# Perceiver layer on one core: keys of each head on 64 partitions of their own, maxima of two heads side by side, rounds of four chunks

**Profiler page.** The page is one execution under the profiler, slowest core; times in us unless marked ns, Lnnn a source line. Parts: engine busy times, 40 slices in busy tenths (PEclk is TensorE's granted clock), DMA queues, the critical chain, the costliest instruction groups (busy, mean ns, idle before and its releaser), DMA issues.

```text
span 175.3 us, 3390 instructions
## 1 busy us (share of the span) xinstructions
PE 166.3 (95%) x1360; PEld 132.8 (76%) x1360; DVE 110.4 (63%) x191; ACT 88.1 (50%) x158; POOL 116.7 (67%) x78
## 2 busy tenths in 40 slices
PE   7699999999999999999999998997988999999993
PEld 7586799976777777777776883376887788888883
DVE  1479497877777777877721449989544644444442
ACT  3276544337575765757767239033164195444430
POOL 1149999329700999999991579986941049999810
DMA  5980069899999997102401820000082297000001
GB/s 164 322 310 0 4 136 193 185 209 226 215 219 267 387 404 247 58 0 62 181 4 32 336 117 2 0 0 0 13 351 118 76 381 263 4 0 0 0 0 34
DMA packets 6436, 24.18 MB, mean 138 GB/s; under 512 B 1298, under 2 KB 1810, under 8 KB 4628
## 3 DMA queue, kind: packets, MB, share of 16 engines
q1 hardware_dynamic: 5876, 22.91, 42.7%
q10 hardware_dynamic: 544, 1.05, 1.8%
HBM read 17.53 MB, written 0.13 MB: 101 GB/s over the span
## 4 chain that ended last, share of the span: by engine, by line
PE 80%; DMA 6%; DVE 4%; POOL 4%; ACT 2%; issue 1%; DVEq 0%; POOLq 0%
PE ps L571 27%; PE ps L644 11%; PE ps L681 10%; PE ps L667 10%; PE ps L854 6%; PE ps L772 4%; DMA ctx_raw<-in_ctxT 3%; PE ps L792 3%; DMA gate_up<-in_wgu 3%; PE ps L653 2%; PE ps L838 2%; POOL gate_up_lo L499 1%; PE ps L717 1%; POOL prod L523 1%; ACT gate_up_hi L361 1%
## 5 line engine op out<-in xcount | busy, mean ns | idle before, releaser
L962 DVE TENSOR_REDUCE part_max<-ps 128x1 f32<-128x1024 f32 x32 | 39.1, 1223 | 13.8 <-PE ps L644 13.8
L352 ACT ACTIVATE probs<-ps 128x512 f32<-128x512 f32 x64 | 34.8, 595 | 17.8 <-PE ps L667 17.7
L499 POOL TENSOR_TENSOR gate_up_lo<-gate_up,gate_up_hi 128x1024 fp32r<-128x1024 f32 x16 | 37.9, 2391 | 4.2 <-ACT gate_up_hi L361 3.9
L504 POOL TENSOR_TENSOR down_lo<-down,down_hi 128x1024 fp32r<-128x1024 f32 x8 | 19.1, 2408 | 10.4 <-DVE th L1144 9.9
L681 PE MATMUL ps<-probs,vals 128*32 128x128 f32 x512 | 20.7, 279 | 0.1
L1143 DVE SCALAR_TENSOR_TENSOR th<-th,ps 128x512 f32<-128x512 f32 x8 | 5.5, 689 | 16.2 <-ACT th L416 16.2
L681 PEld LDWEIGHTS ps<-probs,vals 128*32 128x32 f32 x512 | 12.0, 109 | 4.6 <-ACT probs L352 0.3
L625 PE MATMUL ps<-cs 128*128 128x128 f32 x114 | 14.7, 276 | 0.0
L625 PEld LDWEIGHTS ps<-cs 128*128 128x128 f32 x114 | 13.8, 192 | 0.7 <-issue 0.7
L416 ACT ACTIVATE th<-ps,half_rstd 128x512 f32<-128x512 f32 x8 | 5.5, 690 | 16.0 <-PE ps L571 16.0
L456 POOL TENSOR_SCALAR kstack_b<-mask_u,cs 2x2048 fp32r<-2x2048 uint8 x4 | 8.2, 2060 | 6.6 <-PE ps L571 6.3
(11 more groups left out here) (192 smaller groups left out, 349.2 us busy)
## 6 DMA issues: line engine op xcount, KB each, us to landing
gate_up<-in_wgu SPq DMA_DIRECT2D x8, 1024.0 KB, 6.0
down<-in_wdn SPq DMA_DIRECT2D x8, 512.0 KB, 4.7
kstack_a<-k_hi SPq DMA_DIRECT2D x8, 256.0 KB, 4.4
kstack_b<-k_hi SPq DMA_DIRECT2D x8, 256.0 KB, 5.2
ctx_raw<-in_ctxT ACTq DMA_DIRECT2D x2, 512.0 KB, 6.6
ctx_raw<-in_ctxT SPq DMA_DIRECT2D x2, 512.0 KB, 8.1
kstack_a<-k_lo SPq DMA_DIRECT2D x4, 256.0 KB, 4.8
kstack_b<-k_lo SPq DMA_DIRECT2D x4, 256.0 KB, 4.9
```

The lines of the kernel that those rows point to most:

```text
L352: nc.scalar.activation(probs[:, g % PT, :], ps[:, 4 + g % 2, :], ACT.Exp).then_inc(expd, 1)
L499: nc.gpsimd.tensor_tensor(gu_lo[e][:, kc, :], gu_w[e][:, kc, :], gu_hi[e][:, kc, :].bitcast(F32), ALU.subtract).then_inc(gu_lo_done, 1)
L504: nc.gpsimd.tensor_tensor(dn_lo[e][:], dn_w[e][:], dn_hi[e][:].bitcast(F32), ALU.subtract).then_inc(dn_lo_done, 1)
L962: nc.vector.tensor_reduce(part_max[:, a:a + 1], ps[:, 2 * (a % 2):2 * (a % 2) + 2, :], AX.XY, ALU.max).then_inc(piece_max, 1)
```

**Old kernel.**

| | before |
|---|---|
| median of 3 runs | 176.02 us (175.99 to 177.4) |
| profiled execution, own time | 177.21 us, span 175.3 us |
| TensorE matmul busy | 166.3 us (95%) |
| VectorE / ScalarE / GpSimd busy | 110.4 / 88.1 / 116.7 us |
| granted TensorE clock | 1.00 |
| chain that ended last | PE 80%, DMA 6%, DVE 4%, POOL 4%, ACT 2% |

**Reference program.**

```python
x = x + xattn(layernorm(x), ctx, mask)     # the change acts here
#   q = rms(x) @ wq.T ; k, v = ctx @ wk.T, ctx @ wv.T       16 heads of 16
#   attn = softmax(where(mask, q k^T * 16**-0.5, -inf)) over 2048 keys
#   out = sigmoid(rms(x) @ wg.T) * ((attn v) @ wo.T)
x = x + attn(layernorm(x))                 # differential attention over the heads of one token
x = x + ffn(layernorm(x))                  # router, 8 experts, top 2, silu(gate)*up, down
```

**Modification.** The stack of a pair now has 128 rows, 64 for each head: 16 constant rows (negative maximum, mask, zeros), 16 of the low part, 16 of the high part twice. GpSimd writes rows 0 to 79 of a stack before the keys are copied into it, and the copies come as six transfers of 16 partitions in place of three of 32. A piece of maxima is now one bank of 512 keys for both heads: two matmuls, one on rows 0 to 63 and one on rows 64 to 127, into two banks; its reduction gives two columns, and one reduction over five columns (the fifth holds the floor) gives both heads' maxima. The loop takes four chunks a round while there are maxima to find: two scored, two pieces, two scored, four weighed. There are six buffers of exponentials in place of four. The late weights are loaded after the stack of pair 4 and ahead of those of pairs 5 to 7.

```diff
 S = 2048
 NH, HD = 16, 16
 PAIRS = NH // 2
-ROWS = 2 * HD * 3
-ONES_ROW, MASK_ROW = ROWS, ROWS + 1
-KROWS = ROWS + 2
+HEAD_ROWS = 64
+CONST_ROWS = HEAD_ROWS + HD
+ONES_ROW, MASK_ROW = 0, 1
 BANK = 512
 KCH = S // BANK
 KRING = 5
 KB = S // P
 HALF = 2 * BANK
-NPIECE = NH * S // HALF
+NPIECE = PAIRS * KCH
 CHUNKS = PAIRS * KB // 2
-PT = 4
+PT = 6
+BATCHES = (4,) * 13 + (2,) * 6
+LAG = 2
 VW = 32
 D2 = HD // 2
 SUB = 2 * NH
...
 def constants():
 
     c = np.zeros((P, C_ALL), np.float32)
-    r = np.arange(ROWS)
+    r = np.arange(P)
+    part = r % HEAD_ROWS // HD
     scale = HD ** -0.5
     for j in range(2):
-        own = (r % (2 * HD)) // HD == j
-        c[:ROWS, C_M0 + j] = own * scale
-        c[:ROWS, C_S0 + j] = (own & (r // (2 * HD) == 1)) * -scale
-    c[ONES_ROW, C_KS], c[ONES_ROW, C_KB] = 0.0, 1.0
-    c[MASK_ROW, C_KS], c[MASK_ROW, C_KB] = -MASKED, MASKED
+        own = r // HEAD_ROWS == j
+        c[:, C_M0 + j] = (own & (part > 0)) * scale
+        c[:, C_S0 + j] = (own & (part == 3)) * -scale
+        c[:, C_B0 + j] = r == HEAD_ROWS * j + MASK_ROW
+    c[ONES_ROW, C_KB] = 1.0
+    for j in range(2):
+        c[HEAD_ROWS * j + MASK_ROW, C_KS], c[HEAD_ROWS * j + MASK_ROW, C_KB] = -MASKED, MASKED
     c[:, C_EPS] = LN_EPS / (1.0 - LAM_INIT) ** 2
     c[:, C_ID:C_ID + P] = np.eye(P)
     c[:, C_NEG:C_NEG + P] = -np.eye(P)
...
             sp.dma_start(ctx_raw[:, :, 3 * BANK:4 * BANK], ctxT[:, :, 3 * BANK:4 * BANK]).then_inc(ld_ctx[3], 16)
             load(wqg_s[:], wqg, "wqg")
             load(nw[:], norm_w, "nw")
-            load(mask_u8[ONES_ROW:MASK_ROW + 1, :], mask2, "mask")
+            load(mask_u8[0:CONST_ROWS, :], mask_rows, "mask")
             load(wv_s[:], wv, "wv")
 
             def load_stack(p):
-                m, own = p // 4, slice(32 * (p % 4), 32 * (p % 4) + 32)
-                for part, tile in enumerate((k_hi, k_hi, k_lo)):
-                    sp.dma_start(stack(p)[32 * part:32 * part + 32].bitcast(F32),
-                                 tile[own, m, :].bitcast(F32)).then_inc(kst_loaded[p], 16)
+                sp.wait_ge(kst_const, p + 1)
+                for j in range(2):
+                    own = slice(32 * (p % 4) + HD * j, 32 * (p % 4) + HD * (j + 1))
+                    for part, tile in ((2, k_hi), (3, k_hi), (1, k_lo)):
+                        first = HEAD_ROWS * j + HD * part
+                        sp.dma_start(stack(p)[first:first + HD].bitcast(F32),
+                                     tile[own, p // 4, :].bitcast(F32)).then_inc(kst_loaded[p], 16)
 
             sp.wait_ge(k_hi_done, 2 * KCH - 1)
             sp.wait_ge(k_lo_done, 2 * KCH - 1)
...
             sp.wait_ge(k_hi_done, 2 * KCH)
             sp.wait_ge(k_lo_done, 2 * KCH)
             sp.wait_ge(vproj, KB)
-            for p in range(4, PAIRS):
-                load_stack(p)
+            load_stack(4)
             sp.dma_start(wo_s[:], wo).then_inc(ld["wo"], 16)
             sp.wait_ge(q_turned, 2)
             sp.dma_start(wqkv_s[:], wqkv).then_inc(ld["wqkv"], 16)
             sp.dma_start(wo2_s[:], wo2).then_inc(ld["wo2"], 16)
+            for p in range(5, PAIRS):
+                load_stack(p)
 
             def load_gate_up(e):
                 sp.dma_start(gu_w[e][:], wgu[e]).then_inc(ld_gu[e], 16)
...
                 sp.dma_start(dn_w[e][:], wdn[e]).then_inc(ld_dn[e], 16)
 
             for p in range(PAIRS):
-                sp.wait_ge(kst_loaded[p], 48)
+                sp.wait_ge(kst_loaded[p], 96)
             load_gate_up(0)
             load_gate_up(1)
             for e in range(2, 6):
...
                 act.wait_ge(scored, g + 1)
                 if g >= PT:
                     act.wait_ge(weighed, g - PT + 1)
-                nc.scalar.activation(probs[:, g % PT, :], ps[:, 4 + g % 2, :], ACT.Exp).then_inc(expd, 1)
-                if g % 8 == 5 and g // 8 + 1 < PAIRS:
+                nc.scalar.activation(probs[g % PT][:], ps[:, 4 + g % 2, :], ACT.Exp).then_inc(expd, 1)
+                if g % 8 == 6 and g // 8 + 1 < PAIRS:
                     keep_max(g // 8 + 1)
             act.wait_ge(lam_in, 2)
             nc.scalar.activation(lexp[:], lsum[:], ACT.Exp).then_inc(lam_exp, 1)
...
                                         ALU.pow).then_inc(rstd_ready, 1)
 
             def const_rows(p):
-                r = slice(ONES_ROW, KROWS)
+                r = slice(0, CONST_ROWS)
                 nc.gpsimd.tensor_scalar(stack(p)[r], mask_u8[r, :], cs[r, C_KS:C_KS + 1], cs[r, C_KB:C_KB + 1],
                                         ALU.mult, ALU.add).then_inc(kst_const, 1)
                 pool.wait_ge(kst_const, p + 1)
...
             link(nc.gpsimd.tensor_copy(wv_hi[:], wv_s[:]))
             nc.gpsimd.tensor_tensor(wv_lo[:], wv_s[:], wv_hi[:].bitcast(F32), ALU.subtract).then_inc(wv_split, 1)
             pool.wait_ge(wv_split, 1)
-            link(nc.gpsimd.memset(qstack[ONES_ROW:KROWS, :, :, :].bitcast(F32), 1.0))
-            nc.gpsimd.memset(qstack[ONES_ROW:ONES_ROW + 1, :, :, :].bitcast(F32), 0.0).then_inc(q_rows, 1)
-            pool.wait_ge(q_rows, 1)
+            nc.gpsimd.memset(part_max[:, :, KCH, :], FLOOR).then_inc(floor_set, 1)
             pool.wait_ge(ld["mask"], 16)
             pool.wait_ge(ld["cst"], 16)
-            const_rows(0)
-            const_rows(1)
+            for p in range(4):
+                const_rows(p)
             pool.wait_ge(ctx_lo_done, KC * KCH)
             pool.wait_ge(ctx_hi_done, KC * KCH)
             nc.gpsimd.memset(vals[:, :, :, HD:HD + 1], 1.0).then_inc(v_pads, 1)
             nc.gpsimd.memset(vals[:, :, :, HD + 1:VW], 0.0).then_inc(v_pads, 1)
             pool.wait_ge(v_pads, 2)
-            const_rows(2)
-            const_rows(3)
             pool.wait_ge(vproj, KB)
             for p in range(4, PAIRS):
                 const_rows(p)
...
                     nc.tensor.matmul(ps[:, bank, 0:P], a, a, start=True, stop=True)
 
             def max_piece(a):
-                h, half = divmod(a, 2)
-                p, j = divmod(h, 2)
-                if a % 4 == 0:
-                    pe.wait_ge(kst_loaded[p], 48)
+                p, quarter = divmod(a, KCH)
+                if quarter == 0:
+                    pe.wait_ge(kst_loaded[p], 96)
                     pe.wait_ge(kst_const, p + 1)
                 if a == NPIECE // 2:
                     pe.wait_ge(q_kept, 4)
                 if a == 0:
-                    pe.wait_ge(q_rows, 1)
                     pe.wait_ge(q_kept, 2)
                     pe.wait_ge(k_hi_done, 2 * KCH)
                     pe.wait_ge(k_lo_done, 2 * KCH)
                 if a >= 2:
                     pe.wait_ge(piece_max, a - 1)
-                for n in range(2):
-                    keys = slice(half * HALF + n * BANK, half * HALF + (n + 1) * BANK)
-                    last = nc.tensor.matmul(ps[:, 2 * (a % 2) + n, :], qstack[0:KROWS, p, j, :], stack(p)[0:KROWS, keys],
+                keys = slice(quarter * BANK, (quarter + 1) * BANK)
+                for j in range(2):
+                    rows = slice(HEAD_ROWS * j, HEAD_ROWS * (j + 1))
+                    last = nc.tensor.matmul(ps[:, 2 * (a % 2) + j, :], qstack[rows, p, j, :], stack(p)[rows, keys],
                                             start=True, stop=True)
                 last.then_inc(piece, 1)
 
             def turn_max(p):
-                pe.wait_ge(rowmax, 2 * p + 2)
+                pe.wait_ge(rowmax, p + 1)
                 if p >= 5:
                     pe.wait_ge(acc_kept, 1)
                 for j in range(2):
...
                 for n in range(2):
                     kb = 2 * c + n
                     last = nc.tensor.matmul(ps[:, 4 + g % 2, n * 2 * T:(n + 1) * 2 * T],
-                                            stack(p)[0:KROWS, kb * P:(kb + 1) * P], qstack[0:KROWS, p, :, :],
+                                            stack(p)[:, kb * P:(kb + 1) * P], qstack[:, p, :, :],
                                             start=True, stop=True)
                 last.then_inc(scored, 1)
 
...
             key_projection(6)
             pe.wait_ge(q_tok_kept, 1)
             for p in range(PAIRS):
-                mine = q_tok[:, p].rearrange("t b r -> t (b r)")
-                last = nc.tensor.transpose(ps[0:ROWS, 6 + p // 4, (p % 4) * T:(p % 4 + 1) * T], mine, ident)
+                mine = q_tok[:, 2 * p:2 * p + 2].rearrange("t j b d -> t (j b d)")
+                last = nc.tensor.transpose(ps[:, 6 + p // 4, (p % 4) * T:(p % 4 + 1) * T], mine, ident)
                 if p % 4 == 3:
                     last.then_inc(q_turned, 1)
             key_projection(7)
...
                 nc.tensor.transpose(ps[:, 3, half * T:(half + 1) * T], o1f[:, half * P:(half + 1) * P],
                                     ident).then_inc(oT_ready, 1)
 
-            for g in range(0, CHUNKS + 2, 2):
+            g, a, done = 0, 6, 0
+            for size in BATCHES:
                 if g == CHUNKS - 6:
```

(68 more changed lines are left out.)

**Effect.** The edit cost 5.8% of the run time.

The changed kernel takes 187.22 us (186.32 to 190.17, four runs) where the kernel before takes 176.61 us beside it: ratio 1.058, 95% interval 1.049 to 1.067. It is 10.6 us slower, and 171.0 us was forecast. Its stretches are a little longer than the median's.

What follows compares the result with a forecast made beforehand. TensorE was taken to bound the loop over pairs; 3.9 us from 13 rounds and about 1.2 us from the value projection's six pieces gave 176.0 - 5.0 = 171.0 us, range 168.0 to 174.0.

Steps and rivals of the forecast that it cites:

- TensorE bounds the loop, and a round of four chunks takes 3.1 us: Loop over pairs: TensorE alone would need 2.8 us for four chunks in place of 3.4; waiting for exponentials makes it 3.1.
- The third and fourth chunk do wait for exponentials: Loop round, two score banks: these chunks wait for the first two's exponentials, 0.55 us each; fourth score ends near 1.95 us.
- 3.9 were forecast: Loop over pairs: 0.3 us saved in each of 13 rounds of four chunks, 3.9 us.
- The six pieces inside the value projection save 1.2 us: Value projection: six pieces of maxima placed inside it were to save about 1.2 us.
- The stacks of pairs 5 to 7 come later but ahead of their use: Key stack copies: those of pairs 5 to 7 land later than before, yet before they are needed; no loss counted.
- GpSimd has 3.9 us to spare and the weights come a little sooner: GpSimd, free 3.9 us before needing ScalarE's part: a loop ending 4 to 5 us sooner doesn't run into it.
- The slower way named in the forecast: Stacks of 16-partition transfers, waiting for GpSimd's constant rows, stall TensorE 8 us at first maxima and pair 5: 179 us; slower 0.04.

**Why the prediction was wrong.**

**Main cause.** The new layout needs the keys of a head in 16 partitions of their own, so each of the six transfers of a pair reads and writes only 16 partitions, and three in a row read the same 16. That stream of copies runs at 130 GB/s in place of 198 (24 to 38 us). With the stacks copied by three transfers of 32 partitions the kernel took 174.0 us in place of 187.2. That form keeps the number and shape of all work on the engines but not its meaning (the keys of a head don't meet that head's queries), so it is a measurement and not a remedy. Its 13.2 us are the whole loss of 10.6 us and the gain, near 3 us, that the rest of the change would have brought.

**It is the width and the order, not the number.** In the kernel before, cutting each transfer into two of 16 partitions cost 3.4 us (166 GB/s); cutting each into two of 32 partitions by keys cost nothing (ratio 0.999, 196 GB/s). In the changed kernel, letting the two heads take turns, with the same transfers otherwise, gave 165 GB/s and 178.2 and 178.7 us, where the changed kernel took 186.3 to 187.8. The Trainium skill, "SBUF — State Buffer", section "Door 1: The DMA port swizzle (why `[64,N]` ≈ `[32,N]`)", says that a transfer's bandwidth depends on how many of 16 ports its partitions reach, 4 for partitions 0 to 15 and 8 for 0 to 31. The order of the measured rates agrees; the page gives asymptotes of about 109 and 218 GB/s, where these traces show 130 and 198. The same page, section "Can I just issue two DMAs to hit both halves?", says that the ports are picked by a single transfer's span and that two transfers can't be fused. Here neighbouring transfers on different 16 partitions did run faster together, 165 against 130 GB/s, and the measurement decides. Which resource the two share was not isolated.

**How the slow stream became 10.6 us: two paths to the root.** The root is the inverse root of the variance that the next sublayer needs; what lies behind it kept its length.

- TensorE waits 3.3 us for the first stack and 2.3 us for pair 5's, and runs at half clock (0.50) for some 10 and 6 us behind them. The attention's output reached VectorE at 108.89 us in place of 99.74, 9.2 us later.
- The loads of the gate and up weights wait until all stacks have landed, and GpSimd then splits weights for 30 us, four experts' and a part of the fifth's. In the changed kernel the first of them reached GpSimd at 84.6 us in place of 65.5, it had waited 13.0 us for it, and the root came at 114.55 in place of 101.66 us, right behind the last split.

With spare matmuls in the two waits the clock stayed at 1.00, and the attention's output reached VectorE 6.3 us sooner, at 102.55 us. The kernel took 187.6 us all the same: GpSimd's path alone put the root at 112.74 us. So the waits and the half clock lengthen TensorE's path, and mending them alone gives nothing back. GpSimd's lateness also met VectorE. Between TensorE's projection and the root, VectorE centres and squares; in the changed kernel these two ran beside GpSimd's split:

```profile
109.82 2.14 DVE L915 SCALAR_TENSOR_TENSOR h<-xsum,x 128x256 f32<-128x256 f32 x1
112.00 2.45 DVE L919 CUSTOM_DVE_ANT_0 junk<-h 128x256 f32<-128x256 f32 x1
```

Before, with GpSimd idle, each took little over 0.4 us:

```profile
100.67 0.43 DVE h L905
101.13 0.42 DVE junk L909
```

The Trainium skill, "SBUF — State Buffer", section "Who interferes with whom", says that a VectorE instruction with two inputs in SBUF contends with a GpSimd instruction that reads SBUF. These two have both inputs in SBUF, and the trace agrees with 2.14 and 2.45 us against 0.42. That is 3.7 us on the way to the root in this trace, and with the 9.2 us of TensorE's path it makes the 12.9 us by which the root is late; GpSimd's last split ended at 114.16 us, so it could not have come much sooner either way.

**Point by point.**

- *TensorE bounds the loop, and a round of four chunks takes 3.1 us.* Right. With stacks that came in time, eight chunks with their turn took 6.63 us, where two rounds of 3.1 and a turn of 0.44 make 6.64; before they took 7.26. That it came out to the hundredth is luck: the fourth score ended 2.11 us into a round and not 1.95, and the four weighings took 1.01 us and not 1.14. The third and fourth chunk do wait for exponentials, but for less than was forecast: their scores take 0.78 us where those of the first two take 0.67. The whole loop, up to the end of the last round with maxima, took 42.6 us in place of 46.8: 4.2 us saved, where 3.9 were forecast.
- *The six pieces inside the value projection save 1.2 us.* Wrong, they cost. A piece alone on the two halves takes 0.43 us in place of 0.47, and the projection behind it takes 1.61 us in place of 1.42 (12 matmuls), 0.91 in place of 0.70 (6 matmuls): going over to the halves and back costs about 0.2 us each way (a second piece right behind the first adds only 0.23 us to its 0.43) and uses up what their overlap saves. From the first piece to the end of the projection the form with 32-partition transfers took 10.7 us, and 9.9 before. It then waited 0.5 us for the last values to be copied, where before a piece of maxima filled that time. So 1.2 us were lost where 1.2 were to be won, and that is why it won 2.9 us in all and not 5.
- *The stacks of pairs 5 to 7 come later but ahead of their use.* This step failed, and it decided the outcome. It took the stack's copies at the speed of before. The stack of pair 5 landed at 72.2 us, and TensorE stood 2.3 us for it; the first stack landed at 31.1 us, and was wanted at 28. With copies on 32 partitions and the same order of loading, neither wait was there.
- *GpSimd has 3.9 us to spare and the weights come a little sooner.* Wrong by the same step: the gate and up weights came to GpSimd 19 us later. What its work hangs on is the last stack, which was not followed up in the forecast. Loading the output and second attention weights ahead was itself right: with them put back behind the stacks the changed kernel took 190.3 us in place of 187.2, though TensorE's stall at pair 5 was gone.
- *The slower way named in the forecast*, transfers of 16 partitions that stall the first maxima and pair 5 at a cost of 8 us, is what happened, but for the wait for constant rows, which is a small part (below). It was priced at 179 us, without the wait of the gate and up weights behind the stacks, and it was given 4 chances in 100 with nothing in the rows to bear that out: no row showed a copy of 16 partitions.

**What stays open.** The wait for GpSimd's constant rows ahead of each stack was in all forms of the changed kernel and never taken out by itself. In the changed kernel it held up the copies of pair 4's stack from 46.3 to 48.4 us; with spare matmuls in TensorE's waits that gap was gone, and the gate and up weights came to GpSimd only 1.8 us sooner. So it is worth about 2 us there at most, an estimate from these two traces, and with 32-partition transfers the kernel had no stall on a stack. The half clock's own share on a kernel whose GpSimd is in time was not measured. Nor is it known what the copies share that makes their order count, or whether the source or the destination partitions matter.

**What to carry to other kernels.**

When a layout makes copies within SBUF narrower, price the copies anew: the same bytes in six transfers a pair ran at 196 GB/s on 32 partitions and at 130 on 16, and where narrow ones can't be avoided, an order in which neighbours touch different partitions gave 165. Then follow the last of them to everything that waits for it, on all engines, and not only the engine that bounds the stage: here GpSimd's 30 us of splitting could begin only when the last copy was in and the next weights had been loaded. Splitting the array into row halves paid with two pairs of such matmuls in a block (0.66 us), and not in single pairs between full ones (0.43 us, and 0.2 us more for what followed, in place of 0.47).

**What the runs showed of the hardware that was not expected.**

- A changed order of the same 16-partition transfers moved their rate from 130 to 165 GB/s and the kernel by 8 us (178.2 and 178.7 us where it took 186.3 to 187.8).
- VectorE's instructions on 128x256 with both inputs in SBUF took 2.14 and 2.45 us beside GpSimd's subtractions, and little over 0.4 us without them. In the run with spare matmuls three of them took 0.94, 1.14 and 2.55 us.
- After 3.3 us and 2.3 us without work, TensorE's granted clock stood at 0.50 (1.2 GHz) over 31 to 41 us and 72 to 78 us, though it was busy again. Keeping it at 1.00 with spare matmuls gained nothing here (187.6 us), because GpSimd was as late.
